# The last image pair's affine pass moved from GpSimd to ScalarE, and VectorE's second pack of that pair put ahead, in a binary-convolution kernel

**Profiler page.** How to read it: one execution, slowest core, us unless ns; L and a number is a source line. 1 busy time by engine, 2 the same in 40 slices (tenths; PEclk the granted TensorE clock), 3 DMA queues, 4 the chain that set the end, 5 groups by cost and what they waited for, 6 DMA issues and landing times.

```text
span 510.3 us, 6846 instructions
## 1 busy us (share of the span) xinstructions
PE 481.4 (94%) x2315; PEld 406.6 (80%) x2315; DVE 481.8 (94%) x547; ACT 464.4 (91%) x325; POOL 398.0 (78%) x339
## 2 busy tenths in 40 slices
PE   0398999999999999999999999999999999999995
PEld 0387888888888888888888888888888888888873
DVE  4679999999999999999999999999999999999795
ACT  3899899999999999999999999999999999999731
POOL 1247778888988888898888889888888988888990
PEclk9999999999999999999999999999999999999998
DMA  8999998999999999999999999999999999998459
GB/s 282 432 425 424 403 350 346 398 430 429 426 431 429 426 430 422 428 426 430 428 429 426 430 427 429 429 429 427 429 428 429 429 427 428 430 428 367 193 224 360
DMA packets 20625, 206.55 MB, mean 405 GB/s; under 512 B 2800, under 2 KB 3056, under 8 KB 4976
## 3 DMA queue, kind: packets, MB, share of 16 engines
q1 hardware_dynamic: 20016, 206.12, 96.3%
q10 hardware_dynamic: 576, 0.00, 0.1%
HBM read 103.35 MB, written 102.76 MB: 404 GB/s over the span
## 4 chain that ended last, share of the span: by engine, by line
PE 86%; DVE 3%; issue 1%; ACT 0%; DVEq 0%
PE conv L485 77%; PE conv L494 8%; DVE xt L616 1%; DVE xt L624 1%; PE small L472 1%; DVE pk L608 1%; ACT bot L405 0%; DVEq L95 0%; DVEq L622 0%; DVEq L614 0%
## 5 line engine op out<-in xcount | busy, mean ns | idle before, releaser
L485 PE MATMUL conv<-pk,wT 128*128 128x448 f32 x2016 | 454.1, 380 | 5.6 <-DVE pk L608 3.3
L485 PEld LDWEIGHTS conv<-pk,wT 128*128 128x128 f32 x2016 | 378.8, 189 | 53.1 <-issue 6.4
L304 POOL TENSOR_SCALAR xt<-xt,xscale,xbias 128x1568 f32<-128x1568 f32 x128 | 217.9, 1716 | 68.9 <-DVE pk L608 63.1
L391 ACT ACTIVATE s<-xt,group 128x1568 fp8e4<-128x1568 f32 (+2 forms) x128 | 197.9, 1595 | 4.1 <-DVE group L578 3.3
L616 DVE SCALAR_TENSOR_TENSOR xt<-conv,oscale,xt 128x1792 f32<-128x1792 f32 (+1 forms) x66 | 118.3, 1794 | 5.4 <-POOL xt L304 3.5
L624 DVE SCALAR_TENSOR_TENSOR xt<-bot,oscale,xt 128x1792 f32<-128x1792 f16 (+1 forms) x66 | 119.7, 1814 | 2.7 <-POOL xt L304 2.1
L405 ACT ACTIVATE bot<-conv 128x1792 f16<-128x1792 f32 (+1 forms) x66 | 94.4, 1430 | 28.8 <-PE conv L485 28.8
L608 DVE SCALAR_TENSOR_TENSOR pk<-s 128x1568 fp32r<-128x1568 fp8e4 (+2 forms) x65 | 113.1, 1740 | 4.2 <-ACT s L391 2.8
L584 DVE BATCH_NORM_STATS2 tuples<-xt 128x6 f32<-128x448 f32 x217 | 117.0, 610 | 0.0
L383 ACT ACTIVATE junk<-xt,chan 128x3136 fp8e4<-128x3136 f32 x31 | 90.0, 2902 | 0.0
L378 ACT ACTIVATE junk<-xt 128x3136 fp8e4<-128x3136 f32 x31 | 87.1, 2811 | 0.9 <-DMA xt<-in_x_dram 0.9
(11 more groups left out here) (45 smaller groups left out, 53.5 us busy)
## 6 DMA issues: line engine op xcount, KB each, us to landing
xt<-in_x_dram SPq DMA_DIRECT2D x62, 1568.0 KB, 15.1
out_dram<-xt SPq DMA_DIRECT2D x60, 1568.0 KB, 16.5
xt<-in_x_dram SPq DMA_DIRECT2D x4, 784.0 KB, 9.1
out_dram<-xt SPq DMA_DIRECT2D x6, 448.0 KB, 4.2
out_dram<-xt SPq DMA_DIRECT2D x2, 896.0 KB, 3.8
out_dram<-xt SPq DMA_DIRECT2D x2, 672.0 KB, 3.7
xt<-in_L_conv_weight_dram SPq DMA_DIRECT2D x1, 576.0 KB, 4.7
out_dram<-xt SPq DMA_DIRECT2D x2, 224.0 KB, 3.4
```

Source lines behind the costliest of these rows:

```text
L304: pool.tensor_scalar(part, part, xscale[n % 2][:, h:h + 1], xbias[n % 2][:, h:h + 1], ALU.mult, ALU.add)\
L391: act.activation(s[:, h, lo:hi, :].rearrange("c h w -> c (h w)"), xt[n % NB][:, h, lo * W:hi * W], ACT.Sign, saturate=False, scale=-1.0, b ...
L485: last = pe.matmul(conv[:, c, 0:CHUNK], wT[:, t, :], pk[n % 2][:, c * ROWS + ky:(c + 1) * ROWS + ky, kx:kx + W], start=(t == 0), stop=(t = ...
```

**Timings so far.**

| | before |
|---|---|
| device time, median of 3 runs | 512.01 us (511.88 to 512.19) |
| profiled execution: its time, its span | 512.04 us, 510.3 us |
| TensorE (PE) busy | 481.4 us (94%) |
| VectorE (DVE) busy | 481.8 us (94%) |
| ScalarE (ACT) busy | 464.4 us (91%) |
| GpSimd (POOL) busy | 398.0 us (78%) |
| PE's share of the chain that ended last | 86% |
| granted TensorE clock, mean | 0.997 |
| `scale` on GpSimd, 128x1568, mean over the kernel | 1716 ns, 128 times |
| the last eight `scale` steps (pairs 30 and 31), in one run from 480.83 us | 17.82 us, median of one 1661 ns, longest 5052 ns |
| `parameters(31)` on GpSimd, five small operations | 477.65 to 480.73 us |
| `pack` on VectorE, 128x1568, mean | 1740 ns |

**Reference program.**

```python
# x: (64, 128, 56, 56) float32; weight: (128, 128, 3, 3)
def _gn(v, G=32, eps=1e-5):            # groups of 4 channels, over 4*56*56 values of one image
    ...
    return ((g - m) / jnp.sqrt(s + eps)).reshape(v.shape)

def _L0_conv_ref(x, weight, gamma, beta, bn_mean, bn_var):
    residual = x
    out = binary_activation(x)         # its forward value is sign(x)
    out = binary_conv3x3(out, weight)  # weights: sign(w) * mean(|w|) of the output channel, padding 1
    out = batchnorm_inference(out, gamma, beta, bn_mean, bn_var)
    return out + residual

out = x + _L0_conv_ref(_gn(x), weight, gamma, beta, bn_mean, bn_var)
```

**Patch.** For the last pair alone, GpSimd leaves its affine steps out. ScalarE does them as Identity activations with the same scale and bias: the first image's two halves after `second(30, 1)`, the second image's two halves after `second(31, 0)`. They count on semaphores of their own. On GpSimd, `parameters(31)` comes after the first image's two `scale` steps of pair 30 instead of before them. On VectorE, `pack(31, 1)` comes between `finish_first(30, 0)` and `finish_second(30, 0)` instead of after both.

```diff
--- before.py
+++ after.py
@@ -176,6 +176,7 @@
         affine_ready = sem("affine_ready")
         signed = [sem(f"signed{h}") for h in range(2)]
         scaled = [sem(f"scaled{h}") for h in range(2)]
+        last_scaled = [sem(f"last_scaled{h}") for h in range(2)]
         packed = sem("packed")
         sums_done = sem("sums_done")
         bot_ready = sem("bot_ready")
@@ -340,10 +341,13 @@
             scale(1, 1, 1)
             parameters(2)
             for n in range(2, P):
+                if n == P - 1:
+
+                    continue
+                scale(n, 0, 0)
+                scale(n, 0, 1)
                 if n == P - 2:
                     parameters(n + 1)
-                scale(n, 0, 0)
-                scale(n, 0, 1)
                 scale(n, 1, 0)
                 scale(n, 1, 1)
                 if there(n + 2):
@@ -394,6 +398,14 @@
             def signs_of(n, p):
                 sign(n, 0, p)
                 sign(n, 1, p)
+
+            def scale_last(h):
+                n = P - 1
+                act.wait_ge(affine_ready, 2 * P)
+                for q in range(JP):
+                    part = xt[n % NB][:, h, q * JN:(q + 1) * JN]
+                    act.activation(part, part, ACT.Identity, saturate=False, scale=xscale[n % 2][:, h:h + 1],
+                                   bias=xbias[n % 2][:, h:h + 1]).then_inc(last_scaled[h], 1)
 
             def second(n, g):
                 lo, hi = groups(n)[g]
@@ -440,8 +452,14 @@
                     squares(n + 2)
                 if there(n + 1):
                     signs_of(n + 1, 1)
+                if n == P - 1:
+                    act.wait_ge(signed[1], signs(n, 1, PKN - 1))
+                    scale_last(1)
                 for g in range(1, len(groups(n))):
                     second(n, g)
+                if n == P - 2:
+                    act.wait_ge(signed[0], signs(n + 1, 0, PKN - 1))
+                    scale_last(0)
                 if there(n + 3):
                     mean(n + 3)
                 if there(n + 2):
@@ -610,7 +628,10 @@
 
             def finish_first(n, g):
                 lo, hi = groups(n)[g]
-                dve.wait_ge(scaled[0], JP * (n + 1))
+                if n == P - 1:
+                    dve.wait_ge(last_scaled[0], JP)
+                else:
+                    dve.wait_ge(scaled[0], JP * (n + 1))
                 dve.wait_ge(top_ready, G * n + g + 1)
                 part = xt[n % NB][:, 0, lo * CHUNK:hi * CHUNK].rearrange("o (q m) -> o q m", q=hi - lo)
                 dve.scalar_tensor_tensor(out=part, in0=conv[:, lo:hi, 0:CHUNK], scalar=oscale[0][:, 0:1], in1=part,
@@ -618,7 +639,10 @@
 
             def finish_second(n, g):
                 lo, hi = groups(n)[g][0] * CHUNK, groups(n)[g][1] * CHUNK
-                dve.wait_ge(scaled[1], JP * (n + 1))
+                if n == P - 1:
+                    dve.wait_ge(last_scaled[1], JP)
+                else:
+                    dve.wait_ge(scaled[1], JP * (n + 1))
                 dve.wait_ge(bot_ready, G * n + g + 1)
                 part = xt[n % NB][:, 1, lo:hi]
                 dve.scalar_tensor_tensor(out=part, in0=bot[:, lo:hi], scalar=oscale[1][:, 0:1], in1=part,
@@ -649,6 +673,8 @@
             pack(2, 0)
             for n in range(1, P):
                 finish_first(n, 0)
+                if n == P - 2:
+                    pack(n + 1, 1)
                 finish_second(n, 0)
                 if n == P - 1:
                     finish_first(n, 1)
@@ -657,7 +683,8 @@
                         finish_second(n, g)
                         finish_first(n, g)
                 else:
-                    pack(n + 1, 1)
+                    if n < P - 2:
+                        pack(n + 1, 1)
                     if there(n + 2):
                         group_mean(n + 2)
                     finish_second(n, 1)
```

**Forecast.** The prediction took TensorE to bound the kernel, with one stall near the end that the change removes: 512.01 - 1.4 = 510.6 us, range 510.0 to 511.6.

**After the run.** The edit hardly moved the run time (-0.23%).

The changed kernel takes 511.28 us (median of 20 runs, 510.55 to 511.93) against 512.29 us for the kernel before beside it (20 runs, 511.80 to 513.23). The ratio is 0.9977, 95% interval 0.9971 to 0.9983: 0.23% less, 1.2 us of 512.29; the two medians by themselves differ by 1.0 us. The profiled execution took 510.81 us with a span of 509.0 us; before, it was 512.04 us and 510.3 us.

The account below looks back on a forecast made before the run.

Parts of the forecast that it names:

- The stall: TensorE before chunk 4 of pair 31: a 1.41 us wait, as finish_first(30, 1), freeing its bank, begins only at 495.41.
- Why the finish was late: VectorE's finish_second steps of pair 30 take 3.48 and 2.94 us against 2.08 and 1.56, while GpSimd scales pair 31.
- ScalarE has room: Four steps of about 1.6 us just fit between ScalarE's evictions, 488.75 to 491.95 and 492.9 to 496.1 us.
- the feared 515.0 us: On ScalarE, Identity needs another function table, 1.28 us per load; evictions of chunks 2 and 3 3.0 us later; held unlikely.
- VectorE's new order and GpSimd's parameters: Pair 30: GpSimd ends near 489.5, behind parameters(31) and pack(31, 1); VectorE then finishes at 491.6, 493.2 and 494.8 us.
- The step that missed: Behind chunk 4 of pair 31: evictions, take-outs and last stores hang on TensorE and move with it, 1.4 us earlier.

**Why the prediction was right, and where a step of it missed.**

The main cause of the gain of 1.2 us (ratio 0.9977; the medians are 512.29 and 511.28 us) is that GpSimd's four scale steps of the last pair are gone from under VectorE's finishing steps of pair 30. VectorE so frees two things 2.7 us earlier, TensorE's bank and the stores of pair 30's second group, which start at 494.33 instead of 497.04 us. The first takes TensorE's stall away. That alone is not enough: with VectorE's second pack put ahead and nothing else changed, the stall went too, the stores started only 1.6 us earlier, and the time stayed that of the kernel before (512.10 us, ratio 0.9994). With the four steps moved to ScalarE and nothing else changed, the kernel took 511.25 us, ratio 0.9973.

- **The stall.** The prediction found a stall of 1.41 us ahead of chunk 4 of the last pair, because the finishing step that frees its bank started at 495.41 us. Right: that step now starts at 492.69 us and the 18 matmuls of chunks 3 and 4 run without a gap. The last store is issued 1.44 us earlier.
- **Why the finish was late.** It named VectorE and GpSimd hindering each other, from steps of 3.48 and 2.94 us that elsewhere take 2.08 and 1.56. Right, and shown by a run: with four GpSimd steps on a buffer that nobody uses added to the changed kernel, VectorE's two steps went from 3.61 us back to 4.85 together, and GpSimd's went from 1.66 us to 2.6 each. VectorE's steps that read PSUM were not stretched: finish_first(30, 0) takes 2.08 us while GpSimd scales. The Trainium skill says why, in "SBUF — State Buffer", section "SBUF: two separate sides": VectorE operations with two SBUF inputs and GpSimd operations that read SBUF take a port pair they have in common as an exclusive lock, and the loser waits for the whole instruction. The trace agrees: where VectorE loses, it waits about 1.4 us (3.48 - 2.08), most of a GpSimd step of 1.66.
- **ScalarE has room.** The prediction had its four steps at 1.6 us each, evictions ready by 492.9 and started at 496.1 us. Right: 1.64 us each, ready at 492.80, started at 496.10, and no table load, so the feared 515.0 us did not come.
- **VectorE's new order and GpSimd's parameters.** The prediction counted no gain for them by themselves, but worked its times out with both. With VectorE's pack ahead alone the kernel took 512.10 us, ratio 0.9994 (0.9985 to 1.0003), and with parameters(31) put back in its old place the changed kernel took 510.86 us in a single run. The gain does not come from them: with the four steps on ScalarE and both of these as they were, the ratio was 0.9973. The prediction's times for the end of GpSimd's and of VectorE's work on pair 30, 489.5 and 494.8 us, came out some 0.4 and 0.5 us earlier.
- **The step that missed.** "All behind it hangs on TensorE and moves with it" holds up to the last store, and not behind it. The prediction counted nothing for the store queue, and how soon the end comes after the last issue depends on how full that queue is, which hangs on when the stores of pair 30's second group start. From their start to the end 4,480 KB go out at some 400 GB/s, which alone takes 11.5 us of the 13 to 15 that are left. The runs show it from both sides. With these stores held for 2.8 us and no engine touched, the changed kernel took 514.29 us, 0.55% or 2.8 us more, all of the gain and more. With them cut to 8 columns, the kernel before took 511.49 us and the changed one 510.40: 1.1 us less each. The removal of the stall alone brings nothing that is measured: the kernel with the pack ahead alone and the changed one with four needless GpSimd steps both have no stall, and they took 512.10 and 512.84 us against 512.64 for the kernel before beside them. Their stores of pair 30's second group start only 1.6 us earlier than before, and their spans end 4.9 and 5.0 us behind the last issue, against 4.0 in the changed kernel. With these stores cut to 8 columns as well, the four needless steps cost nothing (509.81 us, against 510.40 without them).

So the number, 510.6 us, was 0.7 us low against a measured 511.28 (0.3 of it because the kernel before measured 512.29 and not 512.01), and the forecast saving of 1.4 us was 1.2 by the ratio. The engines save 1.44 us; behind the last store the profiled executions differ by 0.14 us the other way. That so little was lost there is because the change also starts the stores 2.7 us earlier, which the prediction did not reckon with: in this last step the forecast came out near by luck.

What stays in part open is why the wait behind the last issue differs so much between kernels whose stores are alike: 3.9 us in the profiled execution of the kernel before, 5.0 with the four needless GpSimd steps, from 9.4 and 9.7 us between the first of these stores and the last issue. The traces show where it goes. With the needless steps the stores' full rate of some 400 GB/s ends 1.6 us earlier than in the kernel before, but for 1.5 us more a rest goes out one packet at a time at some 25 GB/s, a sixteenth of 400, as from one DMA engine that lags; the kernel before has no such rest, the one with the pack ahead alone has 1.2 us of it, the changed one 1.0 us. In each of the six profiled kernels that store everything and have it, the last 16 KB packet of the instruction queue, 0.9 to 1.8 us long, falls among these stores; in the kernel before it falls at 494.25 us, ahead of them, while the DMA engines are idle. With the two stores cut to 8 columns the packet fell among the last pair's stores in two kernels, and no rest longer than 0.2 us was left. So the instruction packet probably holds one engine back and takes away what the earlier stores had won; no run moved it alone, and each kernel has one trace.

**What to carry to other kernels.**

Near the end of a kernel, work out two ends: that of the engines' last step with its store, and that of the store queue, counted from the time at which its last unbroken run starts. A change may have to move both. In this kernel VectorE's steps with two SBUF inputs and GpSimd's elementwise steps waited for each other when both were due (VectorE lost 1.4 us behind one GpSimd step of 1.66), so a step moved from GpSimd to an engine with slack shortens VectorE's path without touching VectorE. A gap that closes in the trace of TensorE is not yet time won: compare the last issues and the span's end as well.

**What was not expected of the hardware.**

- The time from the last store's issue (224 KB) to the end of the span was 3.0 us with the queue relieved, 4.0 us in the changed kernel and 5.5 us with the stores held. With the stores held, each of the last three issues took 1.1 us instead of 0.33.
- Holding two stores of 672 KB for 2.8 us, some 15 us ahead of the end, passed on to the end nearly one for one, although the DMA engines had been idle before them.
- GpSimd lost more than VectorE when both were busy: its four scratch steps took 10.58 us instead of 6.6, VectorE's two steps 4.85 instead of 3.61.
- Every trace of a kernel that stores everything, except that of the kernel before, ends with 0.9 to 1.8 us in which the last of the stores goes out at some 25 GB/s after the rest went at 400.
